# Crosswise high and low halves in the first two head projections, with a new order of steps

## What was changed

For projections 0 and 1 (k and q of the first half), the 128 rows are cut in two halves of 64. For chunk pair t (0 or 1), one buffer of 128 rows holds the 64 high rows of that pair in their own half and the 64 low rows of it in the other half. One matmul a chunk with a second table, `pair_slots`, then gives what two gave. ScalarE and VectorE write their parts in two instructions of 64 rows each in place of one of 128. The other six projections keep two matmuls. The lists START, ITEM, SIDE_WORK and END are all in a new order.

```diff
+PAIRED = [0, 1]
...
 START = [
...
-    ("s0_out", 0), ("kq", 0), ("v0_out", 1), ("row_cols_out",), ("p0", 0), ("w2_t_out", 0), ("hat_out", 1),
-    ("p0_t_out", 0), ("anchor_out",), ("hat", 0), ("kq", 1), ("rows_out",), ("v0", 1), ("split", 0), ("s0", 0),
-    ("begin", 0, 0), ("row_cols",), ("hat", 1), ("w2_t", 0), ("s0_out", 1), ("ev_out", 0), ("hidden_out", 0, 0),
...
-    ("values", 0), ("hidden_out", 1, 2), ("hidden", 1, 2), ("proj", 0), ("consts",), ("proj_out", 0),
-    ("hidden", 1, 3), ("probs", 1), ("proj", 1), ("sel", 0, 0), ("probs_out", 1), ("proj_out", 1),
-    ("sel_out", 0, 0), ("router_p", 1), ("sel_out", 0, 1), ("sel", 0, 1), ("values_out", 0), ("sel_out", 0, 2),
...
+    ("kq_out", 1), ("s0_out", 0), ("stats", 1), ("p0", 0), ("s0", 0), ("stats", 2), ("w2_t_out", 0), ("w2_t", 0),
+    ("anchor_out",), ("begin", 0, 0), ("w2_out_out", 0), ("anchor",), ("w2_t", 1), ("norm", 1), ("row_cols_out",),
...
+    ("hidden_out", 0, 4), ("router", 0), ("hidden_out", 0, 5), ("hidden", 0, 1), ("split", 1), ("p0_t_out", 1),
+    ("consts",), ("s0", 1), ("norm", 3), ("gate1", 0), ("probs_out", 0), ("hidden", 0, 2), ("router_p", 0),
...
+    ("norm", 4), ("hidden", 1, 2), ("values_out", 0), ("values_out", 1), ("hidden_out", 1, 1), ("proj_out", 0, 0),
+    ("sel", 0, 0), ("sel", 0, 1), ("sel", 0, 2), ("sel", 0, 3), ("hidden", 1, 3), ("proj_out", 0, 1),
+    ("proj_out", 1, 0), ("proj_out", 1, 1), ("sel_out", 0, 0), ("sel", 1, 0), ("sel_out", 0, 1), ("sel_out", 0, 2),
...
         slot_sel = sb("slot_sel", [P, 4, NC, HC, 4, D], F32R)
+        pair_slots = sb("pair_slots", [P, 2, NC, HC, 4, D], F32R)
...
-        high = sb("high", [P, 2, HN], F32R)
-        low = sb("low", [P, 2, HN], F32R)
+        high_low = sb("high_low", [P, 2, 2, HN], F32R)
...
+        rows_of = slice(0, P // 2), slice(P // 2, P)
...
             def sel_(n, c):
-                k = 2 if HEADS[n][0][0] == "k" else 0
+                k = int(HEADS[n][0][0] == "k")
                 after(S["vec_const"], 1)
-                after(S["low_ready"], n + 1)
+                after(S["low_ready"], splits(n, c // 2) if n in PAIRED else splits(n + 1))
                 reader = ("slots_rest", 3 * n + c) if c else ("slots_first", n + 1)
                 o = claim(("sel", n, c), *reader, ALL)
-                pe.matmul(o, slot_sel[:, k, c].rearrange("p j s d -> p (j s d)"), high[:, n % 2, :],
-                          start=True, stop=False)
-                pe.matmul(o, slot_sel[:, k + 1, c].rearrange("p j s d -> p (j s d)"), low[:, n % 2, :],
-                          start=False, stop=True).then_inc(S["sel_made"], 1)
+                if n in PAIRED:
+                    last = pe.matmul(o, pair_slots[:, k, c].rearrange("p j s d -> p (j s d)"), high_low[:, n % 2, c // 2, :],
+                                     start=True, stop=True)
+                else:
+                    for t in range(2):
+                        last = pe.matmul(o, slot_sel[:, 2 * k + t, c].rearrange("p j s d -> p (j s d)"),
+                                         high_low[:, n % 2, t, :], start=(t == 0), stop=(t == 1))
+                last.then_inc(S["sel_made"], 1)
...
             def consts_(_):
-                link(dve.memset(slot_sel[:].rearrange("p a c j s d -> p (a c j s d)").bitcast(F32), 0.0))
+                dve.memset(slot_sel[:].rearrange("p a c j s d -> p (a c j s d)").bitcast(F32), 0.0)
+                link(dve.memset(pair_slots[:].rearrange("p a c j s d -> p (a c j s d)").bitcast(F32), 0.0))
...
+                for r in range(2):
+                    src = ident[rows_of[r], r * 2 * HC * D:(r + 1) * 2 * HC * D].rearrange("p (c j d) -> p c j d", c=2, j=HC)
+                    for t in range(2):
+                        for k, slots in enumerate(((0, 2), (0, 1)) if r == t else ((1, 3), (2, 3))):
+                            for s in slots:
+                                last = dve.tensor_copy(pair_slots[rows_of[r], k, 2 * t:2 * t + 2, :, s, :], src)
...
-            def proj_(n):
-                dve.wait_ge(S["high_ready"], n + 1)
-                dve.scalar_tensor_tensor(out=low[:, n % 2, :], in0=bank(("proj", n)), scalar=head_bias(n),
-                                         in1=high[:, n % 2, :].bitcast(F32), op0=ALU.add, op1=ALU.subtract)\
+            def proj_(n, t):
+
+                at, to = (rows_of[t], rows_of[1 - t]) if n in PAIRED else (slice(0, P), slice(0, P))
+                dve.wait_ge(S["high_ready"], splits(n, t))
+                dve.scalar_tensor_tensor(out=high_low[to, n % 2, t if n in PAIRED else 1, :],
+                                         in0=bank(("proj", n))[at, :], scalar=head_bias(n)[at, :],
+                                         in1=high_low[at, n % 2, t, :].bitcast(F32), op0=ALU.add, op1=ALU.subtract)\
                     .then_inc(S["low_ready"], 1)
...
-            def proj_(n):
+            def proj_(n, t):
+
+                at = rows_of[t] if n in PAIRED else slice(0, P)
                 act.wait_ge(S["proj_made"], n + 1)
                 if n >= 2:
                     act.wait_ge(S["sel_made"], NC * (n - 1))
-                act.activation(high[:, n % 2, :], bank(("proj", n)), ACT.Identity, bias=head_bias(n))\
-                    .then_inc(S["high_ready"], 1)
+                act.activation(high_low[at, n % 2, t, :], bank(("proj", n))[at, :], ACT.Identity,
+                               bias=head_bias(n)[at, :]).then_inc(S["high_ready"], 1)
```

More of the change, by code:

```diff
@@ L60 @@
 START = [
-    ("stats", 0), ("v0_out", 0), ("warm", 6), ("warm", 4), ("late_rows",), ("kq_w",), ("late_rows_out",),
-    ("v0", 0), ("kq_w_out",), ("norm", 0), ("hat_out", 0), ("stats", 1), ("kq_out", 0), ("kq_out", 1), ("norm", 1),
-    ("s0_out", 0), ("kq", 0), ("v0_out", 1), ("row_cols_out",), ("p0", 0), ("w2_t_out", 0), ("hat_out", 1),
-    ("p0_t_out", 0), ("anchor_out",), ("hat", 0), ("kq", 1), ("rows_out",), ("v0", 1), ("split", 0), ("s0", 0),
-    ("begin", 0, 0), ("row_cols",), ("hat", 1), ("w2_t", 0), ("s0_out", 1), ("ev_out", 0), ("hidden_out", 0, 0),
@@ L66 @@
[L66 to L75, removed]
@@ L76 @@
-    ("stats", 4), ("gate1_out", 1), ("hat_out", 4), ("norm", 4), ("gate1", 1), ("hat", 4), ("router_out", 1),
-    ("values", 0), ("hidden_out", 1, 2), ("hidden", 1, 2), ("proj", 0), ("consts",), ("proj_out", 0),
-    ("hidden", 1, 3), ("probs", 1), ("proj", 1), ("sel", 0, 0), ("probs_out", 1), ("proj_out", 1),
-    ("sel_out", 0, 0), ("router_p", 1), ("sel_out", 0, 1), ("sel", 0, 1), ("values_out", 0), ("sel_out", 0, 2),
-    ("sel_out", 0, 3), ("sel_out", 1, 0), ("sel", 0, 2), ("sel", 0, 3), ("sel", 1, 0), ("sel", 1, 1),
@@ L81 @@
[L81 to L84, removed]
+    ("stats", 0), ("v0_out", 0), ("kq_w_out",), ("warm", 6), ("warm", 4), ("hat_out", 0), ("late_rows",),
@@ new lines @@
+    ("kq_w",), ("v0", 0), ("v0_out", 1), ("kq", 0), ("norm", 0), ("hat", 0), ("v0", 1), ("kq_out", 0), ("kq", 1),
+    ("kq_out", 1), ("s0_out", 0), ("stats", 1), ("p0", 0), ("s0", 0), ("stats", 2), ("w2_t_out", 0), ("w2_t", 0),
+    ("anchor_out",), ("begin", 0, 0), ("w2_out_out", 0), ("anchor",), ("w2_t", 1), ("norm", 1), ("row_cols_out",),
+    ("begin", 0, 1), ("w2_out", 0), ("p0_t_out", 0), ("ev_out", 0), ("w2_t_out", 1), ("p0_t", 0), ("row_cols",),
+    ("begin", 0, 2), ("ev", 0), ("rows_out",), ("w2_out", 1), ("rows",), ("hidden_out", 0, 0), ("w2_out_out", 1),
@@ new lines @@
+    ("split", 0), ("hat", 1), ("hat_out", 1), ("hidden_out", 0, 1), ("norm", 2), ("s0_out", 1), ("hidden", 0, 0),
+    ("gate1_out", 0), ("router_out", 0), ("hidden_out", 0, 2), ("stats", 3), ("hidden_out", 0, 3), ("p0", 1),
+    ("hidden_out", 0, 4), ("router", 0), ("hidden_out", 0, 5), ("hidden", 0, 1), ("split", 1), ("p0_t_out", 1),
+    ("consts",), ("s0", 1), ("norm", 3), ("gate1", 0), ("probs_out", 0), ("hidden", 0, 2), ("router_p", 0),
+    ("hat", 2), ("begin", 0, 3), ("hidden", 0, 3), ("ev_out", 1), ("hidden", 0, 4), ("hidden", 0, 5),
@@ new lines @@
+    ("late_rows_out",), ("expert_out", 0), ("probs", 0), ("gate2_out", 0), ("gate1_out", 1), ("expert_out", 1),
+    ("gate2", 0), ("p0_t", 1), ("expert", 0), ("ev", 1), ("expert_out", 2), ("expert_out", 3), ("hat", 3),
+    ("expert", 1), ("expert", 2), ("expert", 3), ("keep", 4), ("gate1", 1), ("hidden", 1, 0), ("hat_out", 2),
+    ("hat_out", 3), ("mod",), ("router", 1), ("values", 0), ("hat", 4), ("hidden_out", 1, 0), ("delta", 0),
+    ("stats", 4), ("hidden", 1, 1), ("values", 1), ("mod_out",), ("proj", 0), ("proj", 1), ("hat_out", 4),
@@ new lines @@
+    ("norm", 4), ("hidden", 1, 2), ("values_out", 0), ("values_out", 1), ("hidden_out", 1, 1), ("proj_out", 0, 0),
+    ("sel", 0, 0), ("sel", 0, 1), ("sel", 0, 2), ("sel", 0, 3), ("hidden", 1, 3), ("proj_out", 0, 1),
+    ("proj_out", 1, 0), ("proj_out", 1, 1), ("sel_out", 0, 0), ("sel", 1, 0), ("sel_out", 0, 1), ("sel_out", 0, 2),
+    ("router_out", 1), ("sel_out", 0, 3), ("sel_out", 1, 0), ("sel", 1, 1), ("hidden_out", 1, 2),
```

(117 more changed lines are left out.)

## The computation

```python
# layer 0: a mixture of experts with a context of prototypes
nx = layer_norm(x); weights = softmax(nx @ Wq @ (ctx @ Wk).T * 128**-0.5); evidence = weights @ (ctx @ Wv)
combined = concat([nx, evidence, anchor])
h = silu(combined @ e_w1 + e_b1)                      # 3 experts, 256 wide
routed = sum((h @ e_w2 + e_b2) * softmax(combined @ router_W + router_b))
x = x + sigmoid(silu(combined @ gate_w1 + gate_b1) @ gate_w2 + gate_b2) * (routed @ out_w + out_b)
# layer 1: self attention, cross attention (16 heads of 8 features each), MLP
q, k, v = split(modulate(ln(x)) @ W_qkv + b_qkv)
x = x + gate_a * (softmax(q @ k.T * 8**-0.5) @ v @ W_proj + b_proj)
q_c = ln(x) @ W_qc + b_qc;  k_c, v_c = split(ln(context) @ W_kvc + b_kvc)
x = x + softmax(q_c @ k_c.T * 8**-0.5) @ v_c @ W_cproj + b_cproj
x = x + gate_m * (gelu(modulate(ln(x)) @ W_mlp1 + b_mlp1) @ W_mlp2 + b_mlp2)
```

## Where the time went without the edit

| quantity | kernel before |
|---|---|
| median of three runs | 197.88 us |
| profiled execution, its own time | 197.64 us |
| span in the trace | 195.8 us |
| TensorE matmul busy | 185.3 us (95%), 1558 instructions |
| VectorE busy | 145.0 us (74%), 376 instructions |
| ScalarE busy | 141.8 us (72%), 303 instructions |
| GpSimd busy | 112.2 us (57%) |
| chain of work that ended last | TensorE 67%, VectorE 24%, issue 6% |
| granted TensorE clock | 1.00 |

### Its profile

How to read it: one execution, slowest core, us unless ns; L and a number is a source line. 1 busy time by engine, 2 the same in 40 slices (tenths; PEclk the granted TensorE clock), 3 DMA queues, 4 the chain that set the end, 5 groups by cost and what they waited for, 6 DMA issues and landing times.

```text
span 195.8 us, 4352 instructions
## 1 busy us (share of the span) xinstructions
PE 185.3 (95%) x1558; PEld 134.0 (68%) x1558; DVE 145.0 (74%) x376; ACT 141.8 (72%) x303; POOL 112.2 (57%) x125
## 2 busy tenths in 40 slices
PE   6999999999999999889999999999997999799993
PEld 6788644893546798566776766667655677576983
DVE  2763459377757699996899998799987889963451
ACT  4553457824878707999888889789967897899751
POOL 1379939400102532877588797398676898986010
PEclk9999999999999999999999999999999999999999
DMA  4993000000001460401244421455131553100011
GB/s 151 366 410 139 0 0 3 3 0 0 0 0 30 98 144 0 110 18 39 54 110 109 110 65 47 100 114 110 28 83 26 129 111 74 44 0 0 5 54 54
DMA packets 7558, 14.39 MB, mean 73 GB/s; under 512 B 1521, under 2 KB 2033, under 8 KB 7537
## 3 DMA queue, kind: packets, MB, share of 16 engines
q1 hardware_dynamic: 7536, 14.12, 26.7%
HBM read 5.20 MB, written 0.52 MB: 29 GB/s over the span
## 4 chain that ended last, share of the span: by engine, by line
PE 67%; DVE 24%; issue 6%; ACT 2%; POOL 0%; DVEq 0%; POOLq 0%; ACTq 0%
DVE guard L1032 9%; PE banks L526 6%; PE banks L527 5%; PE banks L597 5%; PE banks L652 4%; PE banks L691 4%; PE banks L447 4%; PE banks L788 4%; PE banks L774 4%; PE banks L708 3%; PE banks L660 3%; PE banks L711 3%; DVE hat L891 3%; PE banks L662 3%; DVE first_sb L1055 2%
## 5 line engine op out<-in xcount | busy, mean ns | idle before, releaser
L1319 POOL TENSOR_TENSOR arena<-arena 128x512 f16<-128x512 f32 x64 | 72.9, 1163 | 22.7 <-ACT arena L1207 22.6
L1204 ACT ACTIVATE arena<-banks 128x512 f32<-128x512 f32 x64 | 39.7, 620 | 8.1 <-PE banks L711 8.0
L1032 DVE TENSOR_REDUCE guard<-banks 128x4 f32<-128x512 f32 x64 | 39.8, 682 | 2.6 <-PE banks L691 2.4
L1207 ACT ACTIVATE arena<-banks 128x512 f16<-128x512 f32 x64 | 40.0, 625 | 0.0
L708 PE MATMUL banks<-diag,slots 128*128 128x512 f32 x64 | 30.1, 471 | 2.0 <-DVE guard_t L1042 1.6
L711 PE MATMUL banks<-guard_t,head_sel 128*128 128x128 bf16 x256 | 25.4, 222 | 0.0
L711 PEld LDWEIGHTS banks<-guard_t,head_sel 128*128 128x128 bf16 x256 | 14.5, 98 | 10.5 <-issue 7.4
L691 PE MATMUL banks<-diag,slots 128*128 128x512 f32 x64 | 20.3, 424 | 1.1 <-ACT slots L1193 1.0
L1142 ACT ACTIVATE arena<-banks,abias 128x128 f32<-128x128 f32 x56 | 15.6, 385 | 7.0 <-PE banks L527 6.8
L1274 POOL TENSOR_SCALAR var_eps<-moments 128x4 f32<-128x4 f32 (+1 forms) x11 | 3.0, 275 | 29.2 <-DVE moments L879 25.6
L708 PEld LDWEIGHTS banks<-diag,slots 128*128 128x128 f32 x64 | 12.5, 196 | 6.0 <-DVE guard_t L1042 4.1
(11 more groups left out here) (167 smaller groups left out, 393.0 us busy)
## 6 DMA issues: line engine op xcount, KB each, us to landing
diag<-slots SPq DMA_DIRECT2D x48, 128.0 KB, 2.4
diag<-slots SPq DMA_DIRECT2D x32, 64.0 KB, 2.0
hidden_sb<-in_hidden_w_dram SPq DMA_DIRECT2D x1, 768.0 KB, 8.4
layer_sb<-in_layer_dram SPq DMA_DIRECT2D x1, 768.0 KB, 10.3
late_sb<-in_late_dram SPq DMA_DIRECT2D x1, 640.0 KB, 10.2
hidden_sb<-in_hidden_w_dram SPq DMA_DIRECT2D x1, 580.5 KB, 6.2
res<-in_x_dram SPq DMA_DIRECT2D x2, 256.0 KB, 3.6
arena<-in_ctx_turned_dram SPq DMA_DIRECT2D x2, 256.0 KB, 4.2
```

The costliest lines, as they stand in the source:

```text
L1032: dve.tensor_reduce(guard[:, i % 2, c * HC:(c + 1) * HC], by_batch(bank(("scores", i, c))), AX_X, ALU.max, negate=True).then_inc(S["scores ...
L1204: act.activation(pf[:, n % PR, :], bank(("probs1", i, c)), ACT.Exp, scale=SCALE1)
L1207: act.activation(ph[:, i % 2, c, :], bank(("probs1", i, c)), ACT.Exp, scale=SCALE1)\
L1319: pool.tensor_tensor(pl[:, i % 2, c, :], pf[:, n % PR, :], ph[:, i % 2, c, :], ALU.subtract)\
```

## Measured

The edit cost 1.3% of the run time.

The changed kernel is slower. Its median over 16 runs is 201.41 us, against 198.2 us for the kernel before (also 16 runs). The ratio is 1.013, 95% interval 1.0100 to 1.0159. It leaves out the six most disturbed runs of the changed kernel (201.73 us and over) and so is smaller than the ratio of the two medians, 1.016. The profiled execution took 200.24 us with a span of 198.4 us, 2.6 us more than before.

A forecast was written before the change was run, and what follows sets the result against it. The prediction took TensorE to limit the kernel at 55 to 60 us, with room on the other engines. From 197.9 us it took 1.8 for the removed matmuls and 0.4 for the order: about 195.6 us, range 193.0 to 198.6.

The forecast's parts named there:

- a gain of 0.4 us: Attention items: VectorE busy 18.61 of 20 us, TensorE 19.56, so new order gains little; 0.4 us guessed from idle time.
- nearly all of the 1.8 us from the eight removed matmuls: At 55 to 60 us, eight low-part selection matmuls of 0.23 us leave; nearly all 1.8 us should reach the end.
- where nothing waits for them: 3.1 us of VectorE's table work moves with the constants ahead of the second half's layer 0 scores, where nothing waits.
- The sizes of the extra work: ScalarE two more 64-row writes of 0.70 us, VectorE two of 0.74 plus second table; about 4.6 us more for VectorE.
- The rival of the prediction: VectorE sets when first attention items run; its 4.6 us reach the end, 200.7 us; chance of slower by over 1% 0.18.

## Review

### Why the prediction was wrong

The forecast was 195.6 us, faster by 1.2%. The measured kernel is slower by 1.3%, outside the range.

The main cause is the new order of the steps, which the forecast credited with a gain of 0.4 us. With the new order alone, without any pairing, the kernel takes 201.08 us, 1.0151 of the time before (1.0090 to 1.0211). With the pairing alone in the old order it takes 198.54 us, 1.0032. Within the order, the largest piece found is one wait in the first stage: TensorE waits 0.95 us at 48 us for a PSUM bank held by a ScalarE activation. Listing that activation behind two ScalarE copies whose inputs are ready, and nothing else, took the changed kernel from 1.0130 to 1.0054, 1.5 us; by the traces about 1.2 us of it is gained in the first stage.

The step that failed is "the new order removes no work ... an order can gain little there; I give it 0.4 us". It looked only at how full the engines are in the attention items. An order also decides which engine stands still for what, and which bank a matmul is given. The first stage of the kernel before had no wait of TensorE listed between 3 and 76 us, so a new order there had little to win and much to lose; the changed kernel waits 2.5 us in four places.

The forecast also had no term for the clock. The old first stage seldom meets a lower one: a mean granted clock under 0.992 came in 0 of 41 runs of the kernel before, in 0 of 10 with the pairing in the old order, in 1 of 10 with the pairing, the old order up to the second attention item and the new one behind it, and in 2 of 10 with the kernel before and its 16 matmuls of 8 columns listed earlier; with the whole change it came in 14 of 16. In the changed kernel the two runs at full clock took 198.73 and 200.24 us, nine at 0.989 to 0.991 took 200.03 to 201.73 us and five at 0.983 took 201.77 to 202.63 us. So the new order costs time without it (2.6 us between two traces at full clock), and a lower clock goes with more. No run holds the clock fixed, so the shares stay open.

A second step failed: that nearly all of the 1.8 us from the eight removed matmuls reaches the end. The matmuls do leave and each did cost 0.23 us. In the old order TensorE then waits 0.88 and 0.29 us, and 0.2 us more for a bank, because each half of 64 rows takes as long as a whole one did (684 ns on ScalarE, 750 ns on VectorE) and the halves follow one another; the expert matmul behind the selections starts 0.4 us later than before. A full chain of TensorE instructions was read as TensorE being the only limit; the other two engines were right behind it. In the new order the pairing shows no gain either: 1.0151 without it against 1.0130 with it, and the intervals overlap.

A third step failed: that the tables were moved to a place "where nothing waits for them". VectorE builds them from 31.39 to 38.6 us in the changed kernel, ahead of a normalisation, and the transposes of its output wait 0.94 us. With the new order alone, without the second table, the trace lists no such wait. What that wait costs by itself is open. With the tables built behind the normalisation instead (and two other moves), TensorE waits 1.9 us for the router's softmax. With them cleared first of all and filled at 24 us, beside a busy GpSimd, the copies into them take 7.9 us in place of 3.1, and the kernel takes 204.93 us.

The sizes of the extra work were right: the halves cost as much as wholes, and the table and its copies took 2.7 us against 3.1 us forecast at most. The rival of the prediction, VectorE reaching the end with all its 4.6 us at 200.7 us, came close in time but not in mechanism: with all that extra work in the old order the kernel is only 0.3% slower.

What stays open: about 0.5% of the loss is left with the two copies ahead. The new order of the later items adds 0.4% to the pairing when the old first stage is kept (1.0075 against 1.0032). TensorE's waits for the loads of the diagonal buffer between 76 and 190 us add up to 2.4 us in the changed kernel and 1.1 us with the old first stage and the new order behind it, where the kernel before lists none; but other waits are shorter there, and all listed waits of that stretch are 7.1 us in the changed kernel against 5.0 us before. No run isolated them.

### What to carry to other kernels

Where engines run fixed lists, a new order is a change with its own price: read the waits of the bounding engine in the stage that is reordered, and if there are none, there is little to win. An instruction that stands still for its input blocks all that is ready behind it on its engine (here for 6.00 us, with two copies ready), and a buffer given out by list position is as late as the reader listed for it. Halving an instruction over partitions did not shorten it here (697 to 684 ns on ScalarE, 741 to 750 ns on VectorE), so matmuls that are removed must not have been what hid the writes of their own operands.

### What the runs showed of the hardware

A wait of under a microsecond can be followed by a stretch at half clock. In the changed kernel with 16 matmuls of 8 columns moved later in the first stage, TensorE waited 0.95 us, ran twelve other matmuls of 8 columns, and then ran at the lower of its two levels (1.2 GHz) for 3.4 us. The trace of the whole change has the same wait and the same matmuls, and its clock stayed at 2.4 GHz. So such a wait meets the fall in some runs and not in others: of 16 runs of the whole change 14 had a mean clock under 0.992 and two were at 0.999 and 1.00. The Trainium skill, "TensorE: Matmul & The Clock Gate", Part 1 on the clock gate, says that this clock is set by how busy TensorE has been recently, and calls the length of its slow start run-variable. These runs agree that it varies between runs of one kernel.

What a fall costs depends on what else holds TensorE up. With two ScalarE copies listed ahead of the activation that stands still, the fall from 84.5 to 88 us took the lead over the whole change from 1.64 to 0.37 us (the start of item 3, then of item 4). By item 12 the lead was 1.17 us again, and the waits for the loads of the diagonal buffer in front of items 9 and 12 were shorter (0.27 and 0.62 us against 0.86 and 0.92). Between its runs no cost shows: 198.47 to 199.74 us in five at 0.989 to 0.991, and 199.15 us in the one at 1.00.

Copies on VectorE took longer while GpSimd was busy. The 24 copies into the two tables took 3.1 us with GpSimd idle and 7.9 us with GpSimd busy for 7.30 of 7.72 us. No run moved GpSimd's work alone, so that it is the reason is not shown.
